# Routing rows in four half-width places, and half steps whose activations are rounded from PSUM

### What is the reference?

```python
# x, ctx: (16, 128, 256) f32; WKV recurrence over 128 steps, then a mixture of 16 experts, 6 per token
k = layernorm(x); v = ctx
for t in range(128):                      # per channel
    e1, e2 = exp(pp - q), exp(u + k[t] - q)
    y[t] = (e1 * aa + e2 * v[t]) / (e1 * bb + e2)
    aa, bb, pp = ...                      # decayed running sums
x = x + tanh(g_xattn) * y
h = layernorm(x)
scores = softmax(h @ gate_w.T)
cw = the 6 largest scores of a token, 0 elsewhere        # (T, 16)
for e in range(16):
    out = (silu(h @ w_gate[e].T) * (h @ w_up[e].T)) @ w_down[e].T    # 256 -> 176 -> 256
    y2 = y2 + cw[:, e] * out
x = x + tanh(g_ffn) * y2
```

### What does the change do?

The first 20 steps use `cw_b` as four places of 256 columns, so that a row may be loaded when the step four before has used its place. In these steps both products of VectorE are written to PSUM (`ps_up`), ScalarE rounds from there, and VectorE and no longer GpSimd takes the remainder, just before the next step's products; TensorE's up product two steps on waits for this remainder, since it writes the same place in PSUM, and silu no longer waits for it. The four normalisations of the next block's k are spread over steps 9 to 11, its exponentials (`exps`) are called one step earlier, behind two silus in place of one; the copy of the second unit's routing is called one step earlier on ScalarE, its `route` one step later on VectorE. Loads of k and v are asked for one step earlier, weight splits stand at other steps, and `head_numerator` of the second unit moves into steps 1 and 2.

```diff
--- before.py
+++ after.py
@@ -62,15 +62,17 @@
               + [(0, j, 0, TOK) for j in range(LEAD, TILES)])
 WORK = STEPS_OF_0 + [(b, j, 0, TOK) for b in range(1, BLOCKS) for j in range(TILES)]
 FIRST = (0, LEAD) + tuple(len(STEPS_OF_0) + (b - 1) * TILES for b in range(1, BLOCKS))
+HALVES = 2 * LEAD
 ENDS = tuple(len(STEPS_OF_0) + b * TILES for b in range(BLOCKS))
 
 SPREAD = {**{n: 0 for n in range(4)}, LEAD: 1, LEAD + 1: 1}
 
-SPLITS = {7: 0, 8: 1, 9: 4, 10: 6, 11: 8, 12: 10, 13: 12, 14: 18, 15: 20, 16: 23, 17: 25, 18: 26, 19: 27, 20: 28, 21: 29}
+SPLITS = {7: 2, 8: 4, 9: 5, 10: 7, 11: 9, 12: 11, 13: 13, 14: 18, 15: 20, 16: 23, 17: 25, 18: 26, 19: 27, 20: 28, 21: 29}
 SPLIT_AT = {n: j for j, n in SPLITS.items()}
 
 BESIDE = {
-    "load_k": (2, 0), "load_v": (4, 0), "k_statistics": (7, 1), "k_offsets": (8, 2), "k_normalise": (9, 2),
+    "load_k": (1, 0), "load_v": (3, 0), "k_statistics": (7, 1), "k_offsets": (8, 2), "k_normalise_0": (9, 2),
+    "k_normalise_1": (10, 2), "k_normalise_2": (11, 2), "k_normalise_3": (11, 2), "exps": (12, 4),
     "turn_k": (13, 4), "new_sums_0": (14, 5), "new_sums_1": (15, 5), "load_x": (15, 6), "weigh_new_0": (15, 6),
     "weigh_new_1": (16, 6), "denominator_0": (16, 7), "denominator_1": (17, 7), "weigh_0": (17, 7), "weigh_1": (18, 7),
     "first_steps": (17, 7), "weighed_sums_0": (18, 8), "weighed_sums_1": (19, 8), "numerator": (20, 10),
@@ -289,17 +291,42 @@
         first_hi_ready = signal("first_hi_ready")
         gate_done, up_done, down_done = signal("gate_done"), signal("up_done"), signal("down_done")
         silu_ready, gu_ready, act_ready = signal("silu_ready"), signal("gu_ready"), signal("act_ready")
-        a_hi_ready, a_lo_ready = signal("a_hi_ready"), signal("a_lo_ready")
+        a_hi_ready, a_lo_ready, half_lo_ready = signal("a_hi_ready"), signal("a_lo_ready"), signal("half_lo_ready")
         cw_in = [signal(f"cw_in{i}") for i in range(2)]
+        half_cw_in = [signal(f"half_cw_in{i}") for i in range(4)]
         sum0_ready = signal("sum0_ready")
         out_ready, stored = signal("out_ready"), signal("stored")
 
         def wait_w_lo(engine, j):
             engine.wait_ge(w_lo_ready.sem, j + 1)
 
-        def cw_arrived(n):
-
-            return 16 * sum(len(owners(WORK[i][1])) for i in range(n % 2, n + 1, 2) if i not in SPREAD)
+        def wait_a_lo(engine, n):
+
+            if n < HALVES:
+                engine.wait_ge(half_lo_ready.sem, n + 1)
+            else:
+                engine.wait_ge(a_lo_ready.sem, n + 1 - HALVES)
+
+        def cw_place(n):
+
+            if n < HALVES:
+                return cw_b[:, n % 4 // 2, n % 2 * (TOK // 2):(n % 2 + 1) * (TOK // 2)]
+            return cw_b[:, n % 2, :]
+
+        def cw_free(n):
+
+            if n < HALVES:
+                return n - 3
+            return HALVES - 2 + 2 * (n % 2) if n < HALVES + 2 else n - 1
+
+        def wait_cw(engine, n):
+
+            if n < HALVES:
+                engine.wait_ge(half_cw_in[n % 4].sem, 16 * sum(len(owners(WORK[i][1])) for i in range(n % 4, n + 1, 4)
+                                                               if i not in SPREAD))
+            else:
+                first = HALVES + (n - HALVES) % 2
+                engine.wait_ge(cw_in[n % 2].sem, 16 * sum(len(owners(WORK[i][1])) for i in range(first, n + 1, 2)))
 
         block = ctx.enter_context(nc.Block())
 
@@ -318,11 +345,10 @@
             def spread_cw(n):
                 b, j, t0, w = WORK[n]
                 sp.wait_ge(cw_stored.sem, cw_stored.at(0 if n < LEAD else b + 1))
-                sp.wait_ge(act_ready.sem, n - 1)
+                sp.wait_ge(act_ready.sem, cw_free(n))
                 for e, p0, p1 in owners(j):
-                    sp.dma_start(cw_b[p0:p1, n % 2, 0:w],
-                                 cw_rows[b:b + 1, e, t0:t0 + w].broadcast_to([p1 - p0, w])
-                                 ).then_inc(cw_in[n % 2].sem, 16)
+                    sp.dma_start(cw_place(n)[p0:p1, :], cw_rows[b:b + 1, e, t0:t0 + w].broadcast_to([p1 - p0, w])
+                                 ).then_inc(half_cw_in[n % 4].sem if n < HALVES else cw_in[n % 2].sem, 16)
 
             def store_result(b):
                 for c in range(CC):
@@ -449,7 +475,9 @@
                 if n >= 2:
                     pe.wait_ge(silu_ready.sem, n - 1)
                 by_h(n, ps_gate[:, n % 2, 0:w], 0).then_inc(gate_done.sem, 1)
-                if n >= 2:
+                if 2 <= n < HALVES + 2:
+                    wait_a_lo(pe, n - 2)
+                elif n >= 2:
                     pe.wait_ge(act_ready.sem, n - 1)
                 by_h(n, ps_up[:, n % 2, 0:w], 1).then_inc(up_done.sem, 1)
 
@@ -464,7 +492,7 @@
                     if begins and b > 0:
                         pe.wait_ge(out_ready.sem, CC * (b - 1) + c + 1)
                     times_hi(ps_y[:, c, t0:t0 + w], weights(j, 2, c), a_hi[:, n % 2, 0:w], begins)
-                pe.wait_ge(a_lo_ready.sem, n + 1)
+                wait_a_lo(pe, n)
                 for c in range(CC):
                     mm = times_lo(ps_y[:, c, t0:t0 + w], weights(j, 2, c), a_lo[:, n % 2, 0:w], ends)
                     if ends and c == 0:
@@ -553,9 +581,9 @@
                 act.wait_ge(w_in[j % STAGE].sem, 16 * (j // STAGE + 1))
                 nc.scalar.copy(w_hi[:, j, :], w_raw[:, j % STAGE, :]).then_inc(w_hi_ready.sem, 1)
 
-            def normalise(u, dst, src, mrs_done, norm_done):
+            def normalise(u, dst, src, mrs_done, norm_done, some=range(RUNS)):
                 act.wait_ge(mrs_done.sem, mrs_done.at(u))
-                for i in range(RUNS):
+                for i in some:
                     nc.scalar.activation(dst[:, i, :], src[:, i, :], ACT.Identity, bias=minus_mrs[:, i:i + 1],
                                          scale=rs[:, i:i + 1]).then_inc(norm_done.sem, 1)
 
@@ -628,8 +656,9 @@
                     else:
                         act.wait_ge(x1_new.sem, x1_new.at(u - 1))
                     load_v(UNITS[u][0])
-                if due("k_normalise", n):
-                    normalise(due("k_normalise", n), xk, xk, k_mrs, k_norm)
+                for i in range(RUNS):
+                    if due(f"k_normalise_{i}", n):
+                        normalise(due(f"k_normalise_{i}", n), xk, xk, k_mrs, k_norm, (i,))
                 if due("load_x", n):
                     b = UNITS[due("load_x", n)][0]
                     if b == 1:
@@ -672,8 +701,10 @@
             def silu(n):
                 w = WORK[n][3]
                 act.wait_ge(gate_done.sem, n + 1)
-                if n >= 2:
-                    act.wait_ge(a_lo_ready.sem, n - 1)
+                if 2 <= n < HALVES + 2:
+                    act.wait_ge(act_ready.sem, n - 1)
+                elif n >= 2:
+                    wait_a_lo(act, n - 2)
                 nc.scalar.activation(a32[:, n % 2, 0:w], ps_gate[:, n % 2, 0:w], ACT.Silu).then_inc(silu_ready.sem, 1)
 
             def round_a(n):
@@ -687,7 +718,8 @@
                 act.wait_ge(act_ready.sem, n + 1)
                 if n >= 2:
                     act.wait_ge(down_done.sem, n - 1)
-                nc.scalar.copy(a_hi[:, n % 2, 0:w], a32[:, n % 2, 0:w]).then_inc(a_hi_ready.sem, 1)
+                a = ps_up[:, n % 2, 0:w] if n < HALVES else a32[:, n % 2, 0:w]
+                nc.scalar.copy(a_hi[:, n % 2, 0:w], a).then_inc(a_hi_ready.sem, 1)
 
             for u in range(2):
                 n0, n1 = seq0(u), seq0(u) + runs_of(u)
@@ -736,16 +768,21 @@
                     early_silu = n + 1
                 if n == LEAD - 2:
                     routing_exp(1)
-                if n == LEAD:
+                if n == LEAD - 1:
                     keep_cw(1)
-                if due("turn_k", n):
+                if due("exps", n):
+                    u = due("exps", n)
                     silu(n + 1)
-                    early_silu = n + 1
-                    new_exps(due("turn_k", n))
+                    if n < ENDS[0]:
+                        silu(n + 2)
+                    early_silu = n + 1 if n > ENDS[0] else n + 2
+                    new_exps(u)
                     if n < ENDS[0]:
                         round_a(n + 1)
-                        early_a = n + 1
-                    own_exps(due("turn_k", n))
+                    own_exps(u)
+                    if n < ENDS[0]:
+                        round_a(n + 2)
+                        early_a = n + 2
                 prepare(n)
 
         @block.gpsimd
@@ -788,9 +825,10 @@
 
             def tile(n):
                 w = WORK[n][3]
-                pool.wait_ge(a_hi_ready.sem, n + 1)
-                nc.gpsimd.tensor_tensor(a_lo[:, n % 2, 0:w], a32[:, n % 2, 0:w], a_hi[:, n % 2, 0:w].bitcast(F32),
-                                        ALU.subtract).then_inc(a_lo_ready.sem, 1)
+                if n >= HALVES:
+                    pool.wait_ge(a_hi_ready.sem, n + 1)
```

(23 more changed lines are left out.)

### What does the profiler show before the change?

One profiled execution on the slowest core, in us unless ns is written; L12 is line 12 of the kernel. 1 busy time (PEld: TensorE's weight loads), 2 busy tenths in 40 slices (PEclk: granted clock), 3 DMA queues, 4 the chain that ended last, 5 costly groups with the idle time before them and its releaser, 6 DMA issues.

```text
span 424.1 us, 5924 instructions
## 1 busy us (share of the span) xinstructions
PE 403.3 (95%) x2036; PEld 341.9 (81%) x2036; DVE 245.4 (58%) x497; ACT 181.1 (43%) x324; POOL 196.6 (46%) x157
## 2 busy tenths in 40 slices
PE   1999789899999999999999999999999999999996
PEld 0879788888888888888888888888888888888884
DVE  6887633799445445898436535998436433233332
ACT  5563475533566337332436337232446232322321
POOL 2897536786774234842422335743322332323322
PEclk9999899899999999999999999999999999999999
DMA  8445512343520352321211442322111322212211
GB/s 260 150 129 163 147 39 89 98 152 109 150 90 27 102 175 74 124 70 55 76 51 46 134 123 75 124 75 58 67 52 52 113 73 65 72 53 74 58 68 49
DMA packets 22301, 39.85 MB, mean 94 GB/s; under 512 B 3376, under 2 KB 6224, under 8 KB 22272
## 3 DMA queue, kind: packets, MB, share of 16 engines
q1 hardware_dynamic: 17104, 28.47, 21.6%
q10 hardware_dynamic: 5168, 11.01, 8.4%
HBM read 37.24 MB, written 2.23 MB: 93 GB/s over the span
## 4 chain that ended last, share of the span: by engine, by line
PE 82%; ACT 4%; DVE 4%; DMA 3%; POOL 3%; issue 3%; DVEq 0%; SPq 0%; ACTq 0%; POOLq 0%
PE ps_y L358 9%; PE ps_gate L354 9%; PE ps_y L354 9%; PE ps_y L355 9%; PE ps_up L354 9%; PE ps_up L355 9%; PE ps_up L358 9%; PE ps_gate L355 9%; PE ps_gate L358 9%; POOL w_lo L755 2%; DMA cw_b<-cw_rows 2%; PE ps_mix L407 1%; PE ps_mix L375 1%; DMA xk<-x_tok 1%; DVE bn L843 1%
## 5 line engine op out<-in xcount | busy, mean ns | idle before, releaser
L792 POOL TENSOR_TENSOR a_lo<-a,a_hi 128x512 fp32r<-128x512 f32 (+1 forms) x98 | 124.9, 1275 | 207.3 <-ACT a_hi L690 207.3
L1029 DVE TENSOR_TENSOR ps_up<-a,ps_up 128x512 f32<-128x512 f32 (+1 forms) x92 | 60.0, 652 | 132.9 <-PE ps_up L358 99.0
L690 ACT CAST a_hi<-a 128x512 fp32r<-128x512 f32 (+1 forms) x98 | 56.5, 577 | 185.5 <-DVE a L1032 180.5
L354 PE MATMUL ps_gate<-h_hi,w_hi 128*128 128x512 f32 (+1 forms) x196 | 73.8, 381 | 2.4 <-ACT a L677 2.4
L354 PE MATMUL ps_up<-h_hi,w_hi 128*128 128x512 f32 (+1 forms) x196 | 72.0, 372 | 0.5 <-DVE a L1032 0.5
L355 PE MATMUL ps_up<-h_hi,w_lo 128*128 128x512 f32 (+1 forms) x196 | 71.8, 370 | 0.0
L355 PE MATMUL ps_gate<-h_hi,w_lo 128*128 128x512 f32 (+1 forms) x196 | 71.7, 370 | 0.0
L354 PE MATMUL ps_y<-a_hi,w_hi 128*128 128x512 f32 (+1 forms) x196 | 71.5, 369 | 0.0
L355 PE MATMUL ps_y<-a_hi,w_lo 128*128 128x512 f32 (+1 forms) x196 | 71.4, 369 | 0.0
L677 ACT ACTIVATE a<-ps_gate 128x512 f32<-128x512 f32 (+1 forms) x98 | 54.2, 553 | 36.1 <-PE ps_gate L358 34.4
L1032 DVE TENSOR_TENSOR a<-ps_up,cw_b 128x512 f32<-128x512 f32 (+1 forms) x92 | 59.9, 651 | 13.4 <-DMA cw_b<-cw_rows 10.5
(11 more groups left out here) (102 smaller groups left out, 392.6 us busy)
## 6 DMA issues: line engine op xcount, KB each, us to landing
cw_b<-cw_rows SPq DMA_DIRECT2D x29, 256.0 KB, 3.1
w_raw<-w_all ACTq DMA_DIRECT2D x12, 384.0 KB, 3.7
w_raw<-w_all SPq DMA_DIRECT2D x10, 384.0 KB, 3.8
cw_b<-cw_rows SPq DMA_DIRECT2D x14, 224.0 KB, 2.9
cw_b<-cw_rows SPq DMA_DIRECT2D x14, 192.0 KB, 2.8
cw_b<-cw_rows SPq DMA_DIRECT2D x14, 160.0 KB, 2.5
cw_b<-cw_rows SPq DMA_DIRECT2D x17, 128.0 KB, 2.9
out<-x_x SPq DMA_DIRECT2D x8, 256.0 KB, 4.3
```

The lines of the kernel that those rows point to most:

```text
L354: nc.tensor.matmul(dst, w[0], m_hi, start=start, stop=False)
L690: nc.scalar.copy(a_hi[:, n % 2, 0:w], a32[:, n % 2, 0:w]).then_inc(a_hi_ready.sem, 1)
L792: nc.gpsimd.tensor_tensor(a_lo[:, n % 2, 0:w], a32[:, n % 2, 0:w], a_hi[:, n % 2, 0:w].bitcast(F32), ALU.subtract).then_inc(a_lo_ready.sem, 1)
L1029: nc.vector.tensor_tensor(up, a, up, ALU.mult).then_inc(gu_ready.sem, 1)
```

### What were the times without the change?

| | |
|---|---|
| median of 3 runs | 425.55 us |
| the profiled execution's own time | 426.24 us |
| its span | 424.1 us |
| mean granted TensorE clock | 0.991 |
| TensorE matmul busy | 403.3 us, 95% |
| VectorE busy | 245.4 us, 58% |
| ScalarE busy | 181.1 us, 43% |
| GpSimd busy | 196.6 us, 46% |

### What happened to the run time?

Run time stayed within half a per cent, down by 0.25%.

The changed kernel takes 424.76 us (median of 20 runs) against 425.74 us of the kernel before (20 runs): ratio 0.9975, 95% interval 0.9966 to 0.9985. So about 1.0 us is gained, a fifth of the 5.5 us forecast, and the time lies above the range of 417.0 to 423.5 us.

The account below looks back on a forecast made before the run. TensorE was taken to bound the kernel, with gains only in the first 86 us: about 9 us of waits and lost clock, less 3.5 us for remainders, net 5.5 us, giving 420.0 us, range 417.0 to 423.5.

Parts of the forecast that it names:

- the wait of 2.5 us for the normalised h: TensorE's wait for the second unit's h, put down to VectorE awaiting a routing row; with its slow stretch, 3.9 us gained.
- the two stretches at lower clock: Slow-clock matmuls after TensorE's long waits for h and silu in the half steps; about 1.4 and 1.6 us would return.
- the silu waits: TensorE's two waits for silu in the half steps, 2.4 us; two silus ahead of the exponentials should give most back.
- the wait for a routing row at 69 us and other small waits: A 2.8 us wait at 69.00, starting from the store of the second unit's routing; about 1 us gained with small waits.
- what the remainders on VectorE cost: 20 remainders of 0.42 us: 1 us charged at 31 to 39 us, 1.5 us from 78 us, 1 us for rounding behind exponentials.
- The product of 1.53 us: Example of the sums and denominators standing between tiles on VectorE from 78 us, leaving hardly any room for remainders.
- the backlog: Strongest way to the other side: VectorE's queue from 78 us holds remainders, TensorE waits, clock stays low; 427 us.

### Why was the prediction wrong?

The forecast was 5.5 us of gain, 420.0 us; the kernel gained 1.0 us (424.76 against 425.74 us, ratio 0.9975). It added up about 9 us of waits and lost clock that would come back, and took off 3.5 us for the remainders that VectorE now takes. Of the 9 us, 3.0 us of lost clock did not come, and of the 2.4 us of silu waits the longer one came back as a wait of 2.35 us for which 1 us was charged. Half steps are the first 20 steps, of 256 tokens each.

**The main cause.** Time that TensorE saved was waited out at the next point where it needs the end of a chain of work on other engines. Counted from half step 1, the new places for routing rows and the freed GpSimd put TensorE 2.8 us ahead at half step 9. Half step 11 cannot begin before the second unit's routing is done, and that was done at 57.2 us in both profiles, so 0.3 us of the lead was left. Part of this was the change's own doing: the last two small operations of the routing on VectorE took 1.47 us in place of 0.37 us, because the reordered weight split of tile 11 put a GpSimd subtraction (1.83 us from 55.16 us) beside them. With this split alone moved one step later they took 0.37 us, 1.1 us of the lead was left at half step 11, and the kernel took 423.4 us, ratio 0.9932 (0.9908 to 0.9956). With a second split moved as well, and full clock, 1.4 us was left, and TensorE waited 1.0 us for the routing. The other half of the lead had nowhere to go.

**Right in the outcome, with one of two causes named: the wait of 2.5 us for the normalised h would go.** VectorE no longer waits for a routing row ahead of it, and half step 8 starts 2.4 us sooner. But the four places, to which I put it down, are not enough. With the places and the order alone the wait was still 2.5 us, now because GpSimd brought the inverse deviation behind a remainder and a moved weight split, and the kernel took 425.0 us. With the remainders on VectorE alone, and two places, it was 0.3 us. The normalised h hangs on GpSimd as well as on the row, and only with both halves is the wait gone.

**Wrong: the two stretches at lower clock would be given back, 3.0 us of the 9.** They moved and cost TensorE 1.7 us each as before. This is the largest term that failed. Nor were they worth their length, since waits stood behind them. With useless matmuls in TensorE's waits, the stretch at 51 us was gone, TensorE waited 2.07 us in place of 0.61 us for the routing, and a new slow stretch followed; the stretch at 71 us was gone too, and steps 15 to 20 still took 15.1 us, as with it. The kernel took 425.3 us. Of the 36 runs of the kernel before that were taken with the experiments, the eight with a mean granted clock of 0.992 or less had a median of 426.5 us, the six with 0.998 or more one of 425.7 us: 0.8 us for about 3.4 us of clock, in runs that spread over 2.7 us. Where TensorE no longer waited for the routing, the clock seems to count more: with the one split moved, three runs at 0.990 to 0.991 took 423.6 to 424.4 us and three at 0.994 to 0.996 took 422.4 to 423.3 us. I had added clock losses to waits as if both lay on one path.

**Half wrong: the silu waits would go, 2.4 us.** The one of 0.89 us at half step 12 went, and nothing came in its place. The one of 1.54 us went by name only: TensorE no longer waits for silu but, at the same block of exponentials on ScalarE, for a remainder, 2.35 us. I charged 1 us. A table load (1.28 us), two exponentials (1.27 us) and a weight split (0.83 us) stood ahead of the rounding that this remainder needs. With the rounding put ahead of the exponentials the one wait became two of 1.6 us, and the kernel took 424.7 us: this order only moved the cost. On the table load the Trainium skill, page "ScalarE: Activation LUTs", section "What ACT_TABLE_LOAD costs", states about 1283 ns and a drain of about 1380 ns for every switch. The load agrees with the trace's 1.28 us. The drain does not show: silu ended at 67.90 us, the load began at 67.92 and the exponentials at 69.22 us.

**Wrong: about 1 us from the wait for a routing row at 69 us and other small waits.** VectorE waited 6.1 us in all for rows in the kernel before and not at all in the changed one. TensorE's small waits from 27 to 100 us only changed their names, from 1.5 to 1.4 us: those for a product and for a remainder of GpSimd went, the one for routing grew from 0.5 to 0.9 us, and 0.5 us for the low part of h came.

**Near in sum, by luck: what the remainders on VectorE cost.** I charged 3.5 us, 1 us early, 1.5 us late and 1 us at the exponentials; TensorE waited 3.6 us for remainders. Early it was 0.55 and 0.30 us up to half step 5 and 0.40 us at half step 9, 1.25 us; at the exponentials the 2.35 us above. Late, from 78 us, it did not wait for a remainder at all: steps 18 to 20 follow one another without a gap (8.00 us busy in the 8 us from 78 to 86 us). VectorE was busy for 7.86 us of these and kept up. The product of 1.53 us that I had named took 0.68 us, both times:

```profile
78.62 0.68 DVE L966 TENSOR_TENSOR e_den<-b_h,e_den 128x508 f32<-128x508 f32 x1
```

Whether that or the 2.35 us wait ahead let VectorE keep up was not tested. The danger is real, however: the remainders on VectorE with the old places and order took 429.2 us, ratio 1.0076 (1.0052 to 1.0099), with 7.4 us of waits for them. The longest, 2.7 us, stood behind the routing in its old place, and one of 2.0 us behind a scan at 82 us, where I had feared the backlog. With the new order added the loss is gone.

**Together.** From 27 to 100 us TensorE's waits fell from 6.4 to 5.0 us: 2.5 us for the normalised h, 2.4 us for silu and 0.1 us of small waits less, 3.6 us for remainders more. The clock took the same. TensorE's lead at half step 22 is 1.9 us; what the other 0.5 us of it are was not taken apart. After it both profiles take 331.5 us. The profiles differ by 1.6 us in span, the medians of 20 runs by 1.0 us; the time up to half step 1, between 25.1 and 26.9 us in eight profiles, varies by more than the gain itself.

### What carries over to other kernels?

Before counting a wait as gain, list the points behind it where the engine waits for something else: a lead is worth what is left after the next point where the engine waits for a chain that it doesn't speed up. Count a stretch of low clock in full only if no wait follows it. When work is moved to balance one engine, look at which instruction of the other engine it now runs beside.

### What did the runs show of the hardware that was not expected?

- Small VectorE operations beside GpSimd: two tensor_scalar of 128x16 took 1.47 us while GpSimd subtracted a weight, ending 0.2 us after it, and 0.37 us with that split moved away. The Trainium skill, page "SBUF — State Buffer", section "SBUF: two separate sides", describes a port pair that GpSimd and VectorE (in a 2-port mode, or with two SBUF inputs against a GpSimd operation that reads SBUF) do not share: who starts first has it for the whole instruction. The trace agrees for this pair of operations.
- Long operations took longer beside GpSimd too: VectorE's scans of 128x512 took 1.23 and 1.21 us before, 1.54 and 1.92 us in the changed kernel, and one took 2.89 us with both splits moved. Two GpSimd products, 1.26 and 1.28 us apart from each other before, took 3.46 us back to back in the changed kernel:

```profile
73.06 3.46 POOL L805 TENSOR_TENSOR num_y<-e_den,v_a 128x512 f32<-128x512 f32 x2
76.47 3.98 POOL L811 TENSOR_TENSOR e_h<-e_h,v_a 128x512 f32<-128x512 f32 x2
```

While the second of these pairs took its 3.98 us (1.30 and 1.29 us before), VectorE's product of 128x508 beside it took 0.68 us against 1.53 us before. Which of the two engines loses how much there was not taken apart, and what it costs the changed kernel from 72 to 82 us stays open.
